# Second cross attention of a six-stage decoder on one core: scores in four row groups, two key tiles at a time

## The chip, the core and the metric

The kernel runs on one core of one Trainium2 chip. A core has five engines with their own instruction streams: TensorE (PE in the profile, its weight loads PEld), VectorE (DVE), ScalarE (ACT), GpSimd (POOL) and SyncE (SP), which here only issues transfers. They meet through semaphores; matrix products land in PSUM (eight banks of 512 floats in each of 128 partitions), all else lies in SBUF. The metric is the device time of one execution in microseconds (us).

## What is computed

Two decoder layers over 8 sequences of 56 tokens, width 256, each of self attention, cross attention over 1500 context rows per sequence, and a feed-forward part, with a layer norm behind each. The change is in layer 1's cross attention (16 heads of 16):

```python
q, k, v = proj(hs, Wq, bq), proj(at, Wk, bk), proj(at, Wv, bv)     # at: 1500 context rows
scores = clip(einsum('bhsd,bhtd->bhst', q, k) / 4, -50, 50)
scores = clip(where(attention_mask > 0.5, scores, -10000), -50, 50)
probs = softmax(scores); probs = probs / (probs.sum() + 1e-8)
ctx = einsum('bhst,bhtd->bhsd', probs, v)
delta = layernorm(clip(residual_scale, 0, 0.3) * (ctx @ Wo.T + bo)) * gamma + beta
```

The sum of the exponentials comes as a 17th column of `v` that holds ones.

## The kernel before

Six stages run one after the other: layer 0 self attention, layer 0 cross attention (about 415 to 1540 us of the span), layer 0 feed-forward, layer 1 self attention (`layer1_attention`, up to about 1654), layer 1 cross attention (`layer1_cross_attention`, about 1654 to 1857), layer 1 experts. Each is a `Block` whose engines meet at its end. While layer 0's cross attention runs, it also makes layer 1's keys (`k1_T`) and values (`v1`) in units of 250 context rows and SP stores them to HBM (lines 727 and 732).

The second cross attention takes 96 key tiles of 125 rows, 12 for each of the 8 sequences ("batch" below means one sequence). Key tile i is worked so:

- PE scores it (line 1771): four matmuls, each from 64 rows of `k_T` (4 heads; `q_heads` holds every head's query with zeros outside its own 16 rows) against 4 heads x 56 = 224 columns, into two banks. Two pairs of banks take turns. All is float32, and a float32 matmul shows as two records in the trace. The 64 rows are a row group of the array: the upper and the lower group work side by side.
- DVE clips the 125x896 scores to -50..50 into `clipped`, two buffers (line 1856).
- ACT takes the exponential with the mask as scale and bias per partition, exp(a*x + 50a - 50) with a of 0 or 1 (line 1824), into `probs`, three buffers.
- PE multiplies tile i-2 by the values (line 1755, `product`): 16 matmuls with 17-column weights in four column groups, into an accumulator bank of its own per parity of the batch.

Within a batch the end of the batch before is worked off: DVE copies the accumulator to `acc_sb` after tile 2 (`keep`, line 1863), PE turns it after tile 4 (`turn`, line 1785), DVE normalises after tile 5 (six small linked operations, lines 1875 to 1881), PE merges after tile 7 (line 1793), ACT copies out (line 1829).

SP loads keys and values by halves of a batch (six tiles): one transfer of 750 KB for `k_T` (line 1967) and one of 797 KB for `v` (line 1969). Four halves fit. The first four are issued at the start of self attention; half n waits until half n-4 has been used (`pv`). Behind each of the halves 4 to 12, SP issues one of nine transfers with the experts' weights, 5.3 MB together (`load_expert`, lines 1984 to 1994), on the same queue.

`since(engine, sem, n, lag)` waits until the semaphore's operation of tile n - lag is done. A product has lag 2 to its scores; scores wait for the clip two tiles back.

## Time and profile before

| | |
|---|---|
| median of 3 runs | 1957.03 us (1953.2 to 1959.94) |
| span of the profiled execution | 1951.2 us |
| PE / DVE / ACT / POOL busy | 94% / 69% / 58% / 50% of the span |
| busy time of lines 1771 and 1755 on PE | 102.7 and 57.9 us |
| first to last clip of the second cross attention | 1663.1 to 1828.1 us |

The page gives the profiled execution by its span; no other time of that execution is shown. The span is 5.8 us below the median and 2.0 us below the fastest timed run. Busy shares are of the whole span, over stages with different limits, so the stage that is changed has to be read by itself: its windows, its waits and its timeline.

### The profile page before, as it was taken

How to read it: one execution, taken by the hardware profiler on the slowest of the kernel's cores; microseconds unless marked ns; L12 is line 12 of the kernel's file. 1: busy time of each engine (PE TensorE's matmuls, PEld its weight loads, DVE VectorE, ACT ScalarE, POOL GpSimd, SP SyncE). 2: the span in 40 equal slices, each digit the busy share in tenths (PEclk: the TensorE clock that was granted, in tenths of full speed). 3: DMA queues.
4: the chain of work that ended last, by engine and by line, in shares of the span. 5: the costliest groups of instructions: out<-in, count | busy, mean ns of one | idle time of the engine just before them, and what ended most of it. 6: DMA issues, size and time to landing. Idle time of an engine off the chain costs nothing. (4 is left out here: it accounts for less than half of the span.)

```text
span 1951.2 us, 39271 instructions
## 1 busy us (share of the span) xinstructions
PE 1835.1 (94%) x15517; PEld 963.0 (49%) x15517; DVE 1344.5 (69%) x2353; ACT 1133.3 (58%) x1657; POOL 969.9 (50%) x1021
## 2 busy tenths in 40 slices
PE   7989999989999999999999999999999888899998
PEld 3476888855665333333333333333333456577644
DVE  1353777775667999999999999999800355567622
ACT  2170666645623777767677777777777445666411
POOL 1010455559711887878788787878878310000000
PEclk9999999988999999999999999999999999999999
DMA  6002443466674111111110110110011140466000
GB/s 223 0 2 50 119 126 114 124 167 169 182 187 133 25 21 25 25 21 17 25 25 13 25 25 15 23 25 1 2 43 34 52 129 19 142 191 165 14 0 10
DMA packets 105397, 132.23 MB, mean 68 GB/s; under 512 B 9047, under 2 KB 94875, under 8 KB 104860
## 3 DMA queue, kind: packets, MB, share of 16 engines
q1 hardware_dynamic: 104364, 128.39, 25.1%
q8 instruction: 116, 1.90, 0.4%
q10 hardware_dynamic: 864, 1.51, 0.3%
q14 instruction: 53, 0.43, 0.1%
HBM read 89.78 MB, written 38.55 MB: 66 GB/s over the span
## 5 line engine op out<-in xcount | busy, mean ns | idle before, releaser
L1140 DVE TENSOR_REDUCE c_top<-c_ps 128x1 f32<-128x500 f32 x1344 | 828.6, 672 | 84.5 <-PE c_ps L886 43.4
L805 POOL TENSOR_SCALAR c_values<-c_values 125x896 f16<-125x896 f32 x768 | 721.5, 939 | 253.9 <-ACT c_values L1356 220.5
L1356 ACT ACTIVATE c_values<-c_ps 125x896 f32<-125x896 f32 x768 | 661.0, 916 | 240.2 <-PE c_ps L963 239.9
L975 PE MATMUL c_ps<-c_values,c_total 125*32 125x448 f32 x3072 | 370.3, 553 | 1.5 <-POOL c_values L805 1.5
L886 PE MATMUL c_ps<-kx,c_qx 64*128 64x500 f16 x1152 | 313.4, 382 | 16.7 <-DVE c_top L1140 9.1
L963 PE MATMUL c_ps<-c_qx,kx 64*125 64x448 f16 x1536 | 252.0, 361 | 5.7 <-ACT c_values L1356 5.0
L886 PEld LDWEIGHTS c_ps<-kx,c_qx 64*128 64x128 f16 x1152 | 82.3, 93 | 280.9 <-DVE c_top L1140 221.4
L826 PE MATMUL c_ps<-shared_w,c_rows 128*125 128x256 f32 x768 | 181.5, 379 | 0.0
L826 PEld LDWEIGHTS c_ps<-shared_w,c_rows 128*125 128x125 f32 x768 | 143.9, 187 | 23.6
L980 PE MATMUL c_ps<-c_values 125*16 125x448 f16 x1536 | 144.0, 353 | 0.0
L1824 ACT ACTIVATE c_probs<-c_clipped,c_attend 125x896 f32<-125x896 f32 x96 | 108.3, 1136 | 55.6 <-DVE c_clipped L1856 55.6
L963 PEld LDWEIGHTS c_ps<-c_qx,kx 64*125 64x125 f16 x1536 | 110.6, 135 | 60.4 <-ACT c_values L1356 26.1
L1856 DVE TENSOR_SCALAR c_clipped<-c_ps 125x896 f32<-125x896 f32 x96 | 103.9, 1089 | 52.2 <-PE c_ps L1771 50.1
L2028 POOL MEMSET f_select<- 8x1408 f32 x1 | 1.3, 1264 | 270.6 <-POOLq L1723 270.6
L975 PEld LDWEIGHTS c_ps<-c_values,c_total 125*32 125x32 f32 x3072 | 61.3, 108 | 119.0 <-issue 104.0
L1771 PE MATMUL c_ps<-c_qheads,c_kT 64*125 64x224 f32 x768 | 102.7, 383 | 10.0 <-issue 8.7
L1334 ACT ACTIVATE c_kback<-c_ps,c_sidebk 128x250 f32<-128x250 f32 x84 | 39.3, 467 | 114.6 <-PE c_ps L944 114.6
L944 PE MATMUL c_ps<-c_rows,shared_w 128*128 128x250 f32 x384 | 103.6, 401 | 1.9 <-DMA c_rows<-in_ctx_T 1.9
L948 PE MATMUL c_ps<-shared_w,c_rows 128*125 128x256 f32 x384 | 103.7, 401 | 1.4 <-DVE c_halves L1207 1.4
L1207 DVE TENSOR_TENSOR c_halves<-c_ps,shared_rows 125x256 f32<-125x256 f32 x96 | 40.0, 422 | 91.3 <-PE c_ps L948 63.5
L753 POOL TENSOR_TENSOR c_kback<-c_kback,c_kscale 125x512 f32<-125x512 f32 x48 | 52.2, 1088 | 83.8 <-ACT c_kback L1278 83.8
L980 PEld LDWEIGHTS c_ps<-c_values 125*16 125x16 f16 x1536 | 43.1, 90 | 94.3 <-issue 93.6
(281 smaller groups left out, 2184.8 us busy)
## 6 DMA issues: line engine op xcount, KB each, us to landing
c_rows<-in_ctx_T SPq DMA_DIRECT2D x96, 250.0 KB, 3.1
kx<-k_parts SPq DMA_DIRECT2D x192, 93.8 KB, 3.6
v<-c_halves SPq DMA_DIRECT2D x48, 265.6 KB
c_v<-v SPq DMA_DIRECT2D x16, 796.9 KB
k_parts<-c_parts SPq DMA_DIRECT2D x48, 250.0 KB, 2.5
k_T<-c_kback SPq DMA_DIRECT2D x48, 250.0 KB, 5.0
c_kT<-k_T SPq DMA_DIRECT2D x16, 750.0 KB
f_wgu<-in_f_Wgu SPq DMA_DIRECT2D x2, 1408.0 KB, 18.8
```

The source lines that it names most:

```text
L805: nc.gpsimd.tensor_scalar(probs[:, n % SLOTS], expo[:, n % SLOTS], ROUND_AT, 1.0, ALU.add, ALU.mult).then_inc(s["rounded"], 1)
L826: last = nc.tensor.matmul(bank[:, j * D:(j + 1) * D], rows[:, u % 3, c, j * KP:(j + 1) * KP], kv_w[:, c, of], start=False, stop=(c == C2 - 1),
L886: nc.tensor.matmul(ring(n)[:, 0:BLOCK], qx[of, pair, q0:q0 + 128], kx[of, pair % 2, at * BLOCK:(at + 1) * BLOCK], start=True, stop=True).t ...
L944: last = nc.tensor.matmul(bank[:, 0:UNIT], side_w[:, 0, c, half * 128:(half + 1) * 128], rows[:, a, c, :], start=(c == 0), stop=(c == C2 - 1))
L948: last = nc.tensor.matmul(bank[0:KP, 0:D], rows[:, a, c, half * KP:(half + 1) * KP], side_w[:, 1, c, :], start=(c == 0), stop=(c == C2 - 1))
L963: last = nc.tensor.matmul(ps[0:KP, 4 + 2 * (n % 2) + a, 0:TOKENS], kx[of, pair % 2, keys], qx[of, pair, :], start=True, stop=True)
L975: nc.tensor.matmul(ps[32 * g:32 * g + 32, 3, 0:TOKENS], total[:], expo[:, n % SLOTS, g % 2, :], start=(at == 0), stop=False, skip_group_ch ...
L980: last = nc.tensor.matmul(ps[32 * g:32 * g + HD, 3, 0:TOKENS], v_steps[:, n % KT, h * HD:(h + 1) * HD], probs[:, n % SLOTS, g % 2, :], sta ...
L1140: nc.vector.tensor_reduce(top[:, pair % 2, tile, at:at + 1], ring(n)[:, 0:BLOCK], AX.X, ALU.max)\
L1356: nc.scalar.activation(expo[:, n % SLOTS], ps[0:KP, 4 + 2 * (n % 2):6 + 2 * (n % 2), 0:TOKENS], ACT.Exp, scale=UNSCALE, bias=LN255).then_i ...
L1824: nc.scalar.activation(probs[:, i % 3], clipped[:, i % 2], ACT.Exp, scale=attend[:, 0, at], bias=attend[:, 1, at]).then_inc(s["exp"], 1)
L1856: nc.vector.tensor_scalar(clipped[:, i % 2].rearrange("p (c n) -> p c n", c=C2), ps[0:KP, 2 + 2 * (i % 2):4 + 2 * (i % 2), 0:TOKENS], -50. ...
```

## The change

1. **Scores in four row groups, two tiles together.** A row group is now 32 rows (2 heads), a matmul has 2 x 56 = 112 columns, and a tile takes eight. `score_two(m)` scores tiles 2m and 2m+1 in two passes: in the first, groups 0 and 1 work on tile 2m and groups 2 and 3 on tile 2m+1, in the second the tiles are swapped. PE waits on its own semaphore `half_scored` between the passes. Three pairs of banks take turns in place of two (`BUFFERS`), so the two accumulators become one (bank 6) and the turned rows have one bank (7). Both tiles are reported together. Products lag by four tiles at the pair's start (`product(2m-4)`, `product(2m-3)` behind `score_two(m)`).
2. **Mask in the clip's bound.** The clip's upper bound is a value per partition, `attend[:, 1, n]`, 50 for a kept row and -50 for a masked one; the exponential has neither scale nor bias operand.
3. **Buffers and places.** `clipped` has three buffers, `probs` four. `keep` moves from DVE to ACT (after the exponential of tile 2), `turn` stands behind tiles 6 and 7, `normalise` behind clip 8, `merge` behind tiles 10 and 11.
4. **Stored halves contiguous.** `k1_T` is kept in HBM as 16 blocks of 128 x 2 x 750, `v1` as 16 blocks of 125 x 6 x 272, so one partition's share of a half is one run (6000 and 6528 bytes; before, runs of 3000 and 1088 bytes).
5. **Experts loaded in self attention.** All nine transfers follow the first four halves in `layer1_attention`; the buffers for them are made earlier.

```diff
+    for i in range(EXPERT_LOADS):                       # layer1_attention, SP
+        load_expert(sp, k, d, k.experts_loaded, i)
...
-    load(n)                                             # layer1_cross_attention, SP
-    if n - 4 < EXPERT_LOADS:
-        load_expert(sp, k, d, s["experts"], n - 4)
+    sp.wait_ge(s["pv"], (n - 3) * HALF_TILES)
+    load_half(sp, k, n)
...
+                def score(n, group, c):
+                    b, i = divmod(n, TILES)
+                    half, at = divmod(i, HALF_TILES)
+                    of, heads = slice(32 * group, 32 * group + 32), slice(2 * group, 2 * group + 2)
+                    to = 2 * T * (2 * (group // 2) + c)
+                    return nc.tensor.matmul(
+                        bank(n, group % 2)[:, to:to + 2 * T].rearrange("p (h t) -> p h t", h=2),
+                        k_T[of, b % 2, half, c, at * KP:(at + 1) * KP],
+                        q_heads[of, c, heads, b * T:(b + 1) * T], start=True, stop=True)
+
+                def score_two(m):
+                    n = 2 * m
+                    b, i = divmod(n, TILES)
+                    if i % HALF_TILES == 0:
+                        pe.wait_ge(k.half_loaded[2 * (b % 2) + i // HALF_TILES], 32 * (b // 2 + 1))
+                    since(pe, s["clip"], n + 1, BUFFERS)
+                    for swapped in range(2):
+                        for c in range(C2):
+                            score(n + swapped, 0, c)
+                            score(n + swapped, 1, c)
+                            score(n + 1 - swapped, 2, c)
+                            last = score(n + 1 - swapped, 3, c)
+                        if swapped == 0:
+                            last.then_inc(s["half_scored"], 1)
+                            pe.wait_ge(s["half_scored"], m + 1)
+                    last.then_inc(s["scored"], 2)
...
+                for m in range(TWOS):
+                    b, i = divmod(2 * m, TILES)
+                    score_two(m)
+                    if m >= 2:
+                        product(2 * m - 4)
+                        product(2 * m - 3)
+                    if i == 6 and b > 0:
+                        turn(b - 1)
+                    if i == 10 and b > 0:
+                        merge(b - 1)
...
-                    nc.scalar.activation(probs[:, i % 3], clipped[:, i % 2], ACT.Exp,
-                                         scale=attend[:, 0, at], bias=attend[:, 1, at]).then_inc(s["exp"], 1)
+                    nc.scalar.activation(probs[:, n % PROBS], clipped[:, n % CLIPPED], ACT.Exp)\
+                        .then_inc(s["exp"], 1)
+                    if i == 2 and b > 0:
+                        keep(b - 1)
...
+                    dve.wait_ge(s["scored"], n - n % 2 + 2)
+                    since(dve, s["exp"], n, CLIPPED)
+                    nc.vector.tensor_scalar(clipped[:, n % CLIPPED].rearrange("p (a n) -> p a n", a=2),
+                                            ps[0:KP, 2 * (n % BUFFERS):2 * (n % BUFFERS) + 2, 0:TOKENS], -50.0,
+                                            attend[:, 1, n:n + 1], ALU.max, ALU.min).then_inc(s["clip"], 1)
...
-    k.k1_T = nc.dram_tensor("k1_T", (D, KEYS), F32).ap()
-    k.v1 = nc.dram_tensor("v1", (KEYS, H * (HD + 1)), F32).ap()
+    k.k1_T = nc.dram_tensor("k1_T", (2 * B, 128, C2, HALF), F32).ap()
+    k.v1 = nc.dram_tensor("v1", (2 * B, KP, HALF_TILES, H * (HD + 1)), F32).ap()
```

## Rows read from the trace of the kernel before

**Rows 1.** The page's 40 slices of the span: granted PE clock, in tenths.
```profile
PEclk9999999988999999999999999999999999999999
```
**Rows 2.** Windows: stretch, its length, each engine's busy us (instructions), PEclk, DMA share, GB/s.
```profile
1674.70:1755.00 80.30, 71.56 (x1718) 53.21 (x1720) 50.26 (x64) 47.98 (x46) 0.00 (x0) 0.94 0.68 200
1755.00:1829.00 74.00, 73.63 (x1890) 55.54 (x1888) 56.13 (x75) 52.62 (x51) 0.00 (x0) 1.00 0.43 120
```
**Rows 3.** Groups of 1662 to 1829: busy us, mean ns | idle before, releaser; last the tile view.
```profile
L1824 ACT ACTIVATE c_probs<-c_clipped,c_attend 125x896 f32<-125x896 f32 x95 | 107.1, 1136 | 55.3 <-DVE c_clipped L1856 55.2
...
L1755 PE MATMUL c_ps<-c_probs,c_v 125*17 125x56 f32 x3010 | 56.9, 217 | 1.9 <-ACT c_probs L1824 1.9
...
L1856 DVE TENSOR_SCALAR c_clipped<-c_ps x96: 1072/1092/1093, 1663.1 to 1828.1; 125x896 f32<-125x896 f32 x96
```
**Rows 4.** Waits between 1663 and 1830: who waited for whom, us in total, times, longest.
```profile
DVE c_clipped L1856 <- PE c_ps L1771: 50.1, 74, 4.4
```
**Rows 5.** Timeline of tiles without disturbance: start us, length, engine, line, operation.
```profile
1663.07 2.09 DVE L1856 TENSOR_SCALAR c_clipped<-c_ps 125x896 f32<-125x896 f32 x2 [1.91 <-PE c_ps L1771]
1664.22 0.67 PEld L1771 LDWEIGHTS c_ps<-c_qheads,c_kT 64*125 64x125 f32 x8 [0.78 <-DVE c_clipped L1856]
...
1671.14 0.59 PE L1755 MATMUL c_ps<-c_probs,c_v 125*17 125x56 f32 x32
...
1671.66 1.02 PE L1771 MATMUL c_ps<-c_qheads,c_kT 64*125 64x224 f32 x8
...
1672.62 0.59 PE L1755 MATMUL c_ps<-c_probs,c_v 125*17 125x56 f32 x32
1672.73 1.09 DVE L1856 TENSOR_SCALAR c_clipped<-c_ps 125x896 f32<-125x896 f32 x1 [0.38 <-PE c_ps L1771]
```
**Rows 6.** Timeline where the batch before is turned and normalised.
```profile
1797.55 1.08 PE L1785 MATMUL c_ps<-ident,c_acc 128*56 128x128 f32 x8
...
1798.56 1.02 PE L1771 MATMUL c_ps<-c_qheads,c_kT 64*125 64x224 f32 x8
...
1800.64 0.24 DVE L1875 RECIPROCAL c_sums<-c_ps 56x16 f32<-56x16 f32 x1
...
1802.13 2.07 DVE L1856 TENSOR_SCALAR c_clipped<-c_ps 125x896 f32<-125x896 f32 x2
```
**Rows 7.** Timeline of DVE: the first clip of batches 1, 2, 3 and 4.
```profile
1681.77 1.09 DVE L1856 TENSOR_SCALAR c_clipped<-c_ps 125x896 f32<-125x896 f32 x1 [0.58 <-PE c_ps L1771]
...
1711.87 1.09 DVE L1856 TENSOR_SCALAR c_clipped<-c_ps 125x896 f32<-125x896 f32 x1 [0.44 <-PE c_ps L1771]
...
1731.05 1.09 DVE L1856 TENSOR_SCALAR c_clipped<-c_ps 125x896 f32<-125x896 f32 x1 [0.38 <-PE c_ps L1771]
...
1752.90 1.09 DVE L1856 TENSOR_SCALAR c_clipped<-c_ps 125x896 f32<-125x896 f32 x1 [0.38 <-PE c_ps L1771]
```
**Rows 8.** Timeline of a half that comes late, and of scores after it.
```profile
1684.62 9.82 SPq L1984 DMA_DIRECT2D f_wgu<-in_f_Wgu  x1
...
1689.26 1.26 PE L1771 MATMUL c_ps<-c_qheads,c_kT 64*125 64x224 f32 x8 [4.06 <-issue]
...
1705.76 1.86 PE L1771 MATMUL c_ps<-c_qheads,c_kT 64*125 64x224 f32 x8
```
**Rows 9.** Groups of other stages that are near to what is new.
```profile
L1356 ACT ACTIVATE c_values<-c_ps 125x896 f32<-125x896 f32 x768 | 661.0, 916 | 240.2 <-PE c_ps L963 239.9
...
L413 DVE TENSOR_SCALAR a_kT<-a_ps,a_bqk 128x448 f32<-128x448 f32 x16 | 10.9, 684 | 38.2 <-PE a_ps L345 38.2
...
L163 PE MATMUL a_ps<-a_kT,a_qheads 128*112 128x112 f32 x128 | 15.3, 263 | 0.4 <-DVE a_qheads L1635 0.4
```
**Rows 10.** Self attention: blocked issues in SP's timeline, and SP's wait view.
```profile
1583.03 8.86 SPq L1967 DMA_DIRECT2D c_kT<-k_T  x1
...
1593.05 8.91 SPq L1967 DMA_DIRECT2D c_kT<-k_T  x1
...
SPq L1527 <- PEq L1527: 49.3, 1, 49.3
```

More of the change, by code:

```diff
@@ L1745, in _ @@
                 pe.wait_ge(s["zero"], 1)
-                def product(b, parity, i):
-                    n = b * TILES + i
-                    since(pe, s["exp"], n, 0)
-                    if i == 0:
-                        since(pe, s["acc_sb"], b, 2)
-                    for n in range(4):
-                        for g in range(4):
-                            h = 4 * n + g
-                            last = nc.tensor.matmul(acc(parity)[32 * g:32 * g + HD + 1, n * T:(n + 1) * T],
-                                                    v[:, parity, i, h, :],
-                                                    probs[:, i % 3, column(h) * T:(column(h) + 1) * T],
-                                                    start=(i == 0 and n == 0), stop=True, skip_group_check=True)
-                    last.then_inc(s["pv"], 1)
@@ L1761, in tile @@
-                def tile(b, parity, i):
-                    n = b * TILES + i
-                    if i % HALF_TILES == 0:
-                        pe.wait_ge(k.half_loaded[2 * parity + i // HALF_TILES], 32 * (b // 2 + 1))
-                    if n == 0:
-                        pe.wait_ge(s["q_heads"], C2)
-                    since(pe, s["clip"], n, 2)
-                    for c in range(C2):
-                        for a in range(2):
-                            of, heads = slice(64 * a, 64 * a + 64), slice(4 * a, 4 * a + 4)
-                            last = nc.tensor.matmul(
-                                ps[0:KP, 2 + 2 * (i % 2) + a, c * 4 * T:(c + 1) * 4 * T].rearrange(
-                                    "p (h t) -> p h t", h=4),
-                                k_T[of, parity, c, i * KP:(i + 1) * KP], q_heads[of, c, heads, bass.ds(b * T, T)],
-                                start=True, stop=True)
-                    last.then_inc(s["scored"], 1)
-                    if n >= 2:
-                        product(*before(n - 2))
@@ L1780, in turn @@
-                def turn(b, parity):
-                    pe.wait_ge(s["acc_sb"], b + 1)
-                    since(pe, s["ctx_out"], b, 2)
-                    for n in range(4):
-                        last = nc.tensor.matmul(ps[0:T, parity, n * 128:(n + 1) * 128],
-                                                acc_sb[:, n * T:(n + 1) * T], k.ident[:], start=True, stop=True)
+                pe.wait_ge(s["q_heads"], C2)
+                def score(n, group, c):
[7 more added lines that the diff above has]
+                        q_heads[of, c, heads, b * T:(b + 1) * T], start=True, stop=True)
@@ new lines, in product @@
+                def product(n):
+                    b, i = divmod(n, TILES)
+                    pe.wait_ge(s["exp"], n + 1)
+                    if i == 0 and b > 0:
+                        pe.wait_ge(s["acc_sb"], b)
+                    for a in range(4):
+                        for g in range(4):
+                            h = 4 * a + g
+                            last = nc.tensor.matmul(acc[32 * g:32 * g + HD + 1, a * T:(a + 1) * T],
+                                                    v[:, b % 2, i, h, :],
+                                                    probs[:, n % PROBS, column(h) * T:(column(h) + 1) * T],
+                                                    start=(i == 0 and a == 0), stop=True, skip_group_check=True)
+                    last.then_inc(s["pv"], 1)
@@ L1787, in turn, with merge @@
+                def turn(b):
+                    pe.wait_ge(s["acc_sb"], b + 1)
+                    if b >= 1:
+                        pe.wait_ge(s["ctx_out"], b)
+                    for a in range(4):
+                        last = nc.tensor.matmul(ps[0:T, 7, a * 128:(a + 1) * 128],
+                                                acc_sb[:, a * T:(a + 1) * T], k.ident[:], start=True, stop=True)
                     last.then_inc(s["turned"], 1)
-                def merge(b, parity):
+                def merge(b):
@@ L1796, in merge @@
                     last.then_inc(s["merged"], 1)
-                sequences(pe, tile, ((4, turn), (7, merge)), (lambda: product(*before(KT - 2)),
-                                                              lambda: product(*before(KT - 1))))
+                for m in range(TWOS):
[8 more added lines that the diff above has]
+                        merge(b - 1)
@@ L1800, in _ @@
+                for n in range(KT - 4, KT):
+                    product(n)
+                turn(B - 1)
+                merge(B - 1)
                 pe.wait_ge(s["ctx_out"], B)
```

132 lines of the change are left out of this document (60 added, 72 removed).

## The prediction

> **What bounds it now.** The chain that ended last covers only the last stage, so I went by stage: slices, windows, then groups, waits and timeline of the changed loop. The loop runs from the first clip at 1663.1 to the last at 1828.1, 165.1 us for 96 tiles [rows 3]. In its second part PE is busy 73.6 of 74.0 us at clock 1.00, DVE 56.1, ACT 52.6 [rows 2]: PE bounds it. DVE's idle time is ended by PE's scores, 50.1 us of it [rows 4]. A tile takes PE 0.52 us for a product and 0.96 us for scores, 1.48 together [rows 5]. A batch without trouble takes 19.18 us (1711.87 to 1731.05); one took 30.10 and one 21.85 [rows 7]. These two lose 10.9 + 2.7 = **13.6 us**. The cause is seen in rows 8: an expert transfer of SP blocks the queue for 9.8 us behind a half, the next half is late, PE idles 4.1 us until an "issue" (a DMA's semaphore), and then scores run at a lower clock, 1.86 for 1.02 us; the first part of the loop has clock 0.94 and 200 GB/s, the second 1.00 and 120 [rows 1, 2].
>
> **Experts in self attention: -13.6 us.** The four first halves are issued there, 10.0 us apart when the queue is full (1583.03, 1593.05), so they end near 1614. Then SP waits 49.3 us for the stage's end, from about 1603 to 1652.5 [rows 10]. Nine experts' transfers, 5.3 MB, at the 200 GB/s of rows 2 take 27 us and end near 1641: 11 us of cover. If the cover fails, only late landing remains, and the loop asks for its fifth half about 13 us after it starts. I book nothing for it. In the loop SP is moved past nothing: it has the halves alone. Each of the two disturbed batches should become a plain one.
>
> **Halves contiguous: 0.** The halves now take 10.0 us each in a full queue [rows 10]. In the new loop the first load starts when product 5 is done, about 13 us in, and twelve at 10.0 us end at 133 us; the tile that needs the last one is reached at about 133 us (below). So with no gain at all they are just in time, and longer runs should only help. The stores in layer 0's cross attention keep their number and bytes, with fewer runs for v: booked at 0, between -1 and +1 us.
>
> **Scores: what one pass takes.** A group's record with 224 columns streams 0.187 us at the full clock: 8 records in 4 rounds take 1.02 us including the last record's length of 0.35 (224 x 2 columns at 2.4 GHz) [rows 5], so the first weight load shows (0.10 us), the later ones are hidden, and two groups run side by side. With 112 columns a round streams 0.093 us, and a 125-column weight load no longer hides with certainty. Bounds: 0.093 (streaming only), and 0.133 (rows 9: 128 records of 112 columns with 112-column weights, one group at a time, 15.3 us, 0.119 each with fills, times 125/112). I take 0.11, since the fills in that row are not in a round. The last record's length is 0.26 (263 ns at 112 columns) [rows 9]. A pass: first load 0.10, stagger of four groups 0.02, three further rounds 0.33, last record 0.26: **0.71 us**. PE's own wait between the passes shows nowhere; the nearest is the first clip's end (1663.07 + 1.09 = 1664.16) to PE's load (1664.22), 0.06 us [rows 5]; bounds 0.02 and 0.2. Behind this wait stand the second pass, two products and, through `scored`, both clips. Two passes: 0.71 + 0.06 + 0.71 = **1.48 us**, and 0.04 to the clip (1671.66 + 1.02 = 1672.68, the clip at 1672.73).
>
> The Trainium skill (TensorE: Matmul & The Clock Gate, Part 3: Packing small matmuls) has four row groups with 512 columns at 3.07 times the speed of one. By that alone, 16 records of 0.093 take 0.49 us a pass before the drain, where my sum has 0.54; the forecast would move by some 5 us down.
>
> **The new bound is a ring, not PE.** `score_two(m)` waits for clip 2m-2 (three buffer pairs, both of its tiles needed), and clip 2m waits for both passes. So two tiles cost clip, 0.06, 1.48, 0.04. The clip: now 1.09 [rows 3]; with a per-partition operand, row L413 takes 0.684 for 448 elements, 0.217 above 448/0.96 ns, while the present clip is 0.156 above 896/0.96 ns. So +0.06: **1.15**; lower bound 1.09. The ring: 1.15 + 0.06 + 1.48 + 0.04 = **2.73 us for two tiles**. Against it: PE has 1.40 until products can start (the last scores start at 1.22, plus 0.18: the 0.28 between the last scores and the product's start in rows 5, less 0.09 of streaming), then 0.52 + 0.38 for two products, 2.30. DVE has 2 x 1.06 = 2.1 (two clips in a row take 2.09 now, so the second starts after 1.00). ACT has exponentials without the operands: 0.92 in row L1356 against 1.14 now [rows 3, 9], 1.9 for two. All three fit below 2.73, so ACT's gain and DVE's moved copy are worth nothing in the ring. A longer lag of the products costs one more tile pair at the end, where only the last product is behind the last exponential as before: 0.
>
> **Batch ends.** The turn takes PE 1.01 us (1797.55 to 1798.56) [rows 6]; 2.30 + 1.01 - 2.73 delays the ring by 0.6. Normalising takes DVE 1.5 (1800.64 to 1802.13) [rows 6] and now stands between clip 8 and clip 9: clip 10 starts 1.5 + 1.06 after clip 8's end in place of 1.58, so +1.0. `keep` on ACT meets the first product of a batch within 0.1. Together **1.65 us** at each of 7 batch ends. The accumulator of one bank is behind this.
>
> **The sum.** First to last clip: 47 pairs x 2.73 = 128.3, plus 7 x 1.65 = 11.6, plus 1.06 for the last tile: 141.0 us against 165.1. Gain 24.1. The first clip comes 0.45 later (1.52 in place of 1.07), the last exponential is shorter by 0.2. **Net -23.9 us.** Of this 13.6 is the stalls; the rest is 8 x 1.3, as a batch is 6 x 2.73 + 1.65 = 18.0 against 19.2. The last half is needed at tile 90: 45 x 2.73 + 6 x 1.65 = 133 us. The span becomes 1951.2 - 23.9 = 1927.3; the median lies 5.8 above the span, so 1957.0 - 23.9 = **1933.1 us**. Own bounds: a round 0.093 to 0.133 moves the pair by -0.10 to +0.14 (-5 to +7 us), the own wait -2 to +7, the clip's operand -3 to 0: 1922 to 1947.
>
> **Rivals.**
> - *Four groups are no faster than needed* (no change). If a group's next weights load only after its stream ends, a round is 0.093 + 0.10, a pass +0.26, a pair 3.26: 47 x 3.26 + 7 x 1.0 + 1.1 = 161.3; with the first clip 1 us later the gain is 3 us, 1954. Against it: in rows 5 three rounds fit into 1.02 - 0.35 - 0.10 = 0.57, 0.19 each, which is streaming alone, in the same row group. The same time comes if four streams share what two have now. Chance 0.10. It is what the Trainium skill says (same page and part): a weight load overlaps running matmuls only where the row group differs; rows 5 disagree, with 0.19 us a round and not 0.29.
> - *PE's clock falls in the ring* (slower). PE would now have a drain in every pair, and the loop before ran at half clock after a wait: scores 1.86 [rows 8]. At half clock a pass is about 0.17 + 0.02 + 0.57 + 0.44 = 1.20, a PE round of work for two tiles about 3.9, 47 x 3.9 + 8 = 191: 1933 + 50 = 1983 if it lasts. It decides from half of the loop on. Against it: waits of 0.4 us, not 4, and the page's slices fall to 8 in only a few places of a span in which PE stops briefly everywhere [rows 1]. Chance 0.06, taken at 1970.
> - *Halves still late.* If longer runs made a half take 12 us, the last lands at 13 + 144 = 157 in place of 133: 1957. It decides above 10.1 us a half. Nothing in the rows speaks for slower runs. Chance 0.04, at 1948.
> - *The pass is shorter than I think* (rounds at 0.093, own wait 0.02, clip 1.09): 47 x 2.5: 1922, and some overlap at the batch ends: 1918. Chance 0.06.
> - *The change does not take hold*: the ring may leave batches at 19.2 us, so that only the stalls go: 1943. This is within the range; chance 0.08, the two passes then at 1.68 us.
>
> **Numbers.** Forecast 1933 with 0.66 (own range 1922 to 1947). 8 in 10 and the bounds of the costs need 1918 to 1953. A measurement can tell about 0.3%, 6 us. Faster: 0.66 + 0.08 + 0.06 + 0.03 of late halves, and a little of the first rival: 0.85. Same: 0.08. Slower: 0.07.
>
> **What would show it.** Right: no idle time of over 1 us before PE's scores; batches near 18.0 us, all alike; clip pairs 1.06 apart and then 1.67; the score group's last record 0.71 us after a pass starts; clip mean 1.15, exponential 0.92; the last expert transfer landed before 1650. Wrong: rounds of 0.19, PEclk below 0.9 in the loop, a batch with a step of several us (late half), or self attention longer than before.

## The result, and the profile after

| | before | after |
|---|---|---|
| median of 9 runs each | 1957.03 us (1949.5 to 1964.51) | 1944.26 us (1939.06 to 1950.93) |
| ratio, 95% interval | | 0.9941 (0.992 to 0.9961) |
| profiled execution, its span | 1953.2, 1951.2 us | 1939.06, 1937.3 us |
| first to last clip | 1663.1 to 1828.1: 165.1 us | 1657.8 to 1812.4: 154.6 us |
| batches, first clip to first clip | 18.7 30.1 19.2 21.8 19.2 19.2 19.2 | 19.5 20.4 18.9 19.0 20.8 19.6 19.8 |
| last clip to the end | 123.0 us | 124.9 us |

The change makes the kernel faster by 0.4 to 0.8%; 1.2% was forecast (1933 us). The sign is right and the time lies in the range, but only about half of the gain is there. The medians differ by 12.8 us. The profiled spans differ by 13.9: the loop gives 10.5, an earlier first clip 5.3, the tail takes 1.9. The 5.3 us are not the change's: in the profiles of all these kernels the first clip stands anywhere between 1655.8 and 1669.7. So from here on the loop's own length is compared. The profiled execution of the kernel after is the fastest of its nine runs, 5.2 us below their median, with a mean granted clock of 0.986 where the others have 0.977 to 0.985; its loop may be on the short side.

The page of the kernel after, clock slices, groups and the instruction queue of part 3:

```profile
PEclk9999999989999999999999999999999999899999
...
q8 instruction: 122, 2.00, 0.4%
...
L1891 DVE TENSOR_SCALAR c_clipped<-c_ps,c_attend 125x896 f32<-125x896 f32 x96 | 105.9, 1144 | 42.3 <-PE c_ps L1735 42.3
...
L1839 ACT ACTIVATE c_probs<-c_clipped 125x896 f32<-125x896 f32 x96 | 91.0, 949 | 64.0 <-DVE c_clipped L1891 57.0
...
L1735 PE MATMUL c_ps<-c_qheads,c_kT 32*125 32x112 f32 x1536 | 70.9, 298 | 20.4 <-DVE c_clipped L1891 14.1
```

Against [rows 3]: the clip went from 1.09 to 1.14 us, the exponential from 1.14 to 0.95, and scores from 102.7 us of PE to 70.9. PE now waits for the clip, 14.1 us, which it did not before: the ring that the prediction describes is there (scores wait for the clips of the pair before, and the clips wait for the scores). Windows of the loop (columns as in [rows 2]): its start, the part in which halves are loaded, and the end, where all have landed:

```profile
1655.00:1673.60 18.60, 14.46 (x371) 11.47 (x368) 11.10 (x11) 10.65 (x12) 0.00 (x0) 0.72 0.01 3
1673.60:1790.30 116.70, 94.75 (x3489) 76.22 (x3486) 84.67 (x102) 69.30 (x83) 0.00 (x0) 1.00 0.46 167
1790.30:1813.00 22.70, 19.88 (x766) 16.24 (x766) 18.70 (x28) 14.07 (x17) 0.00 (x0) 1.00 0.02 4
```

Matmul records per us (the count behind PE's busy time, over the length) are 29.9 while halves come in at 167 GB/s, and 33.7 when none does. The clock is full in both; at the start it is 0.72.

Timeline of two undisturbed tiles of after:

```profile
1798.76 2.21 DVE L1891 TENSOR_SCALAR c_clipped<-c_ps,c_attend 125x896 f32<-125x896 f32 x2 [0.56 <-PE c_ps L1735]
...
1799.97 1.50 PE L1735 MATMUL c_ps<-c_qheads,c_kT 32*125 32x112 f32 x32 [0.36 <-DVE c_clipped L1891]
...
1801.39 0.98 PE L1766 MATMUL c_ps<-c_probs,c_v 125*17 125x56 f32 x64
1801.53 2.21 DVE L1891 TENSOR_SCALAR c_clipped<-c_ps,c_attend 125x896 f32<-125x896 f32 x2 [0.56 <-PE c_ps L1735]
```

Pair to pair is 1801.53 - 1798.76 = **2.77 us**, where the prediction has 2.73; both passes take 1.50, where it has 1.48. The ring is as it was worked out. What is not is this, in the same kernel, while a half is loading:

```profile
1736.95 0.70 PE L1735 MATMUL c_ps<-c_qheads,c_kT 32*125 32x112 f32 x15 [0.36 <-DVE c_clipped L1891]
1738.62 0.18 PEld L1735 LDWEIGHTS c_ps<-c_qheads,c_kT 32*125 32x125 f32 x1 [1.15 <-issue]
1738.62 1.12 PE L1735 MATMUL c_ps<-c_qheads,c_kT 32*125 32x112 f32 x17 [0.97 <-issue]
...
1739.67 0.82 PEld L1766 LDWEIGHTS c_ps<-c_probs,c_v 125*17 125x17 f32 x64
```

The 15 records and the 17 are two passes of 16, so PE stops **between the fifteenth and the sixteenth record of one pass**, the two records of its eighth and last matmul. No semaphore wait stands there in the code, so "issue" here is nothing that another engine or a half holds back. The pair is then 4.06 long in place of 2.77 (the next clips start at 1735.75 and 1739.81). Eleven such stops lie between 1673.6 and 1790.6, at any instruction of a score pass or product, and none in the last 22 us. They measure 0.76 to 1.73 us from the start of one PE instruction (weight loads counted) to the start of the next; below, a stop is such a step of over 0.75 us that no wait for another engine explains. In the DMA records of the instruction queue (q8: 122 packets, 2.00 MB, so 16 KB each) one packet comes about every 4.0 us in the loop, once per 256 PE instructions on average, and all eleven stops end 2.3 to 2.9 us after such a packet's start. The packet ahead of the stop shown starts at 1735.91, 5.25 us behind the one before it: it came late. That isn't so of each: of the six stops of over 1.1 us, three follow packets that came 4.75 to 5.25 us behind the one before, three follow packets at 3.69 to 4.00.

The wait view of 1650 to 1820 adds them up:

```profile
DVE c_clipped L1891 <- PE c_ps L1735: 42.3, 41, 2.5
PE c_ps L1735 <- DVE c_clipped L1891: 14.1, 28, 1.3
PEld c_ps L1735 <- PE c_ps L1735: 12.8, 48, 0.4
PEld c_ps L1735 <- issue: 12.5, 24, 1.2
PEld c_ps L1766 <- issue: 11.3, 16, 1.7
...
PE c_ps L1766 <- issue: 8.4, 11, 1.5
```

The third row is the wait between the passes, 48 of them at 0.27. The "issue" rows of PEld cover also short turns from one kind of work to the next; the long ones are the stops.

### The profile page after: what moved, and what is told of

Read it like the earlier page. It is cut to its first block and busy times, and to the rows that moved or that the text cites. A ratio compares the mean times of both kernels' runs of the same rounds, so it can differ in the third digit from the quotient of the medians.

```text
span 1937.3 us, 40808 instructions
## 1 busy us (share of the span) xinstructions
PE 1805.5 (93%) x16285; PEld 949.8 (49%) x16285; DVE 1345.0 (69%) x2345; ACT 1116.3 (58%) x1665; POOL 967.1 (50%) x1021
## 5 line engine op out<-in xcount | busy, mean ns | idle before, releaser
L968 PEld LDWEIGHTS c_ps<-c_qx,kx 64*125 64x125 f16 x1536 | 111.1, 135 | 60.1 <-ACT c_values L1361 25.7
L1891 DVE TENSOR_SCALAR c_clipped<-c_ps,c_attend 125x896 f32<-125x896 f32 x96 | 105.9, 1144 | 42.3 <-PE c_ps L1735 42.3
L1839 ACT ACTIVATE c_probs<-c_clipped 125x896 f32<-125x896 f32 x96 | 91.0, 949 | 64.0 <-DVE c_clipped L1891 57.0
L1735 PE MATMUL c_ps<-c_qheads,c_kT 32*125 32x112 f32 x1536 | 70.9, 298 | 20.4 <-DVE c_clipped L1891 14.1
```

The costliest lines, as they stand in the source:

```text
L968: last = nc.tensor.matmul(ps[0:KP, 4 + 2 * (n % 2) + a, 0:TOKENS], kx[of, pair % 2, keys], qx[of, pair, :], start=True, stop=True)
L1839: nc.scalar.activation(probs[:, n % PROBS], clipped[:, n % CLIPPED], ACT.Exp)\
L1891: nc.vector.tensor_scalar(clipped[:, n % CLIPPED].rearrange("p (a n) -> p a n", a=2), ps[0:KP, 2 * (n % BUFFERS):2 * (n % BUFFERS) + 2, 0: ...
```

## The experiments

The explanation to be tested, called theory S: PE's instruction stream is denser now (192 instructions, weight loads counted, per two tiles in place of 160), and while halves are loaded the next block of instructions comes late. Its rivals: the layout of the halves, a late half, the clock, the work at the batch ends, or row groups that never were worth what the sum said. A single run can lie some 7 us from a kernel's median (before: 1949.5 to 1964.51 around 1957.03), so the loop and its batches tell more. Beside the times stands that of the kernel before, measured together with them. Loops, batches and stops are those of one profiled execution each.

**No loads in the loop.** Four halves stay in place and are used again.

```diff
-                for n in range(4, 2 * B):
-                    sp.wait_ge(s["pv"], (n - 3) * HALF_TILES)
-                    load_half(sp, k, n)
```

> The loop of the second cross attention leaves out its twelve later loads of keys and values, so batches 2 to 7 compute with the rows of batches 0 and 1. The changed kernel's loop (first to last clip) takes 154.6 us; eleven gaps of about 1 us stand in PE's stream, each ended by 'issue' and each just behind the start of an instruction fetch, all of them while the halves are being loaded. Theory S (PE's own instructions come late, because their fetch shares the DMA engines with the halves): the gaps go, batches are 18.2 us as the undisturbed steps add up, the loop about 146 us, with some 3 us of low clock at its start left. Rival D (PE's stream is too dense for the fetch whatever else runs: 192 PE instructions in 2.77 us in place of 160 in 2.95): the gaps stay, loop 153 to 155. Rival R (the gaps are the ring's own waits, drawn as issue): no change, 153 to 155.

1934.17 us (before: 1963.16); loop 146.3, batches 18.6 19.4 18.2 18.2 18.7 18.5 18.4. The window 1670 to 1805:

```profile
1670.00:1805.00 135.00, 114.70 (x4362) 93.33 (x4350) 105.73 (x131) 84.56 (x101) 0.00 (x0) 1.00 0.02 4
```

32.3 matmul records per us, where after has 29.9 beside its loads: 154.6 - 146.3 = 8.3 us of the loop went with the loads, though no half was ever late (in after each is in place 11.9 to 14.0 us before its first tile). Some of the 8.3 is the clock, which is low for 6.8 us at the start here and for 10.2 in after. Of the stops one is left, 1.5 us inside a product at 1680.25, with no load anywhere near and a packet that came on time (4.33 us behind the one before, 2.6 ahead of the stop's end). So the loads bring most of the stops, not all. A plain batch of 18.2 is the 18.0 of the prediction.

**The old layout in HBM** (`k1_T` as rows of all keys, `v1` as rows of 272, the halves cut out of them again).

```diff
-    sp.dma_start(k_T[:, parity, half], k.k1_T[n])
+    sp.dma_start(k_T[:, parity, half], k.k1_T.rearrange("(c p) n -> p c n", p=128)[:, :, n * HALF:(n + 1) * HALF])
```

> Part 4 of the change undone alone: keys and values stand in HBM as before, so a half comes in runs of 3000 and 1088 bytes. If long runs hold the instruction fetch up on the engines they share (a v run now takes 0.248 us where it took 0.048), the gaps become fewer or shorter, loop 148 to 151. If it is the share of time that the five engines are busy (6.2 us a half now, 7.2 with short runs), the gaps become more, loop 155 to 160. By the prediction the loop stays within 1 us of 154.6 either way, as no half is late.

1947.99 us; loop 156.3, of which the first batch has 22.0 at a clock that stays low for longer (17.1 us, after: 10.2). The other batches are 20.4 18.9 19.0 20.6 18.8 20.3, the same as after's within 0.8: part 4 is worth nothing that one profile can tell.

**Half of the products left out** (heads 8 to 15 are not multiplied by the values; the accumulator starts at 1.0 in place of 0).

```diff
-                    for a in range(4):
+                    for a in range(2):
```

> Only heads 0 to 7 are multiplied with the values (8 of the 16 matmuls of each product are left out), so two tiles take 128 PE instructions in place of 192 and PE 0.45 us less. If the gaps come from how fast PE uses up its instructions, most of them go (8 us) and the turn of a batch fits better (0.45 us less at 7 batch ends, 3 us): loop about 144 us. If the gaps have nothing to do with that, only the turn is won: about 151 us. Either way a plain pair of tiles stays at 2.77 us, since the ring of clip and scores bounds it and not PE's work.

With less work it got **slower**: 1970.96 us, loop 181.0, batches of 22.6 to 24.6. Window and timeline:

```profile
1663.00:1724.00 61.00, 52.40 (x961) 41.80 (x962) 36.13 (x38) 29.75 (x35) 0.00 (x0) 0.51 0.28 103
```
```profile
1691.39 2.48 PE L1735 MATMUL c_ps<-c_qheads,c_kT 32*125 32x112 f32 x32 [0.40 <-DVE c_clipped L1891]
...
1693.80 0.95 PE L1766 MATMUL c_ps<-c_probs,c_v 125*17 125x56 f32 x32
```

The clock is at its half level, 1.2 GHz, for the first 61 us and again in later stretches (mean 0.61 over the loop): both passes take 2.48 for 1.50. PE waits for the clip in each pair, and with half of the products these waits were a larger part of it when the clock fell. This says nothing on S; it shows that the prediction's clock rival is a real cliff, and that after stands not far from it.

**The same, with PE kept busy by two filling matmuls per product** (f16, 256 columns, in a corner of a bank that nothing reads).

```diff
+                    for _ in range(2):
+                        nc.tensor.matmul(ps[:, 6, 4 * T:4 * T + 256], k.ident_h[:],
+                                         bcast(k.ident_h[:].unsqueeze(1), [128, 2, 128]),
+                                         start=False, stop=True, skip_group_check=True)
```

> As the run with half the products (heads 0 to 7 only), with two f16 matmuls of 256 columns added to each product, written to columns that nobody reads: PE streams as long as in the full kernel, with 136 PE instructions for two tiles in place of 192. The run without the filling had PE at half clock for most of its loop (181.0 us). If thin PE work was the cause of that, the clock stays at full here and the loop is 143 to 150 us; gaps from late instructions should be fewer than in the full kernel (15 of over 0.75 us). If something else in that edit slowed it, the loop stays near 181.

1935.48 us (before: 1955.76); loop **147.1**, batches 18.9 and then six of 18.6, though all halves are loaded. The stretch of the loads:

```profile
1676.00:1786.50 110.50, 105.29 (x2524) 70.47 (x2518) 85.49 (x107) 69.91 (x83) 0.00 (x0) 1.00 0.48 175
```

PE is busy for 105.3 of 110.5 us, the loads are there (175 GB/s, after: 167), and no stop is. What is different from after is 136 instructions per two tiles in place of 192 (22.8 matmul records per us). So beside these loads, of halves alone, the stops also need a dense stream.

**The old loop, with 8 tiny matmuls added to each product,** so 192 instructions per two tiles as after.

```diff
+                    for _ in range(8):
+                        nc.tensor.matmul(ps[0:32, 6 + parity, 400:408], k.ident_h[:, 0:32], k.ident_h[:, 0:8],
+                                         start=False, stop=True, skip_group_check=True)
```

> The old loop with the experts in self attention (loop 151.4, no gap of over 0.75 us after its start), with eight tiny f16 matmuls (8 columns, 16 PE instructions) added to each product, whose results nobody reads: 192 PE instructions for two tiles, as in the changed kernel, in place of 160. Tiny matmuls cost PE about 0.2 to 0.5 us a tile by themselves, evenly: batches 21.5 to 25 without gaps. If density alone brings gaps, they appear here too, over 0.75 us and ended by issue, where the tile time is below some 3.2 us for two; with slower tiles there may be none, as 192 in 3.4 us is 56 a us.

1965.14 us (before: 1956.66); loop 168.3, batches 20.3 21.3 21.9 21.3 21.3 21.3 21.3 against 19.2 without them, but no stop of over 0.75 us once the loop runs, and only one of 0.5. The stretch of the loads:

```profile
1684.00:1810.00 126.00, 125.69 (x3473) 98.17 (x3476) 85.63 (x114) 79.67 (x76) 0.00 (x0) 1.00 0.46 154
```

The added matmuls cost their own time on a PE that is the bound, and the pair grows to 3.55 us with them. So the count per tile isn't what matters but the count per us: 27.6 records per us are fed beside the loads with next to no stop. After's plain pairs ask for 96 records in 2.77 us, 34.7 per us, and those are not.

**The value load over all DMA engines** (125 partitions cut into 112 and 13).

```diff
-    sp.dma_start(v[:, parity, tiles].rearrange("p t h e -> p t (h e)"), k.v1[n]).then_inc(k.half_loaded[n % 4], 16)
+    for rows in (slice(0, 112), slice(112, KP)):
+        sp.dma_start(v[rows, parity, tiles].rearrange("p t h e -> p t (h e)"), k.v1[n][rows])\
+            .then_inc(k.half_loaded[n % 4], 16)
```

> Each transfer of v is cut into one of 112 partitions and one of 13. 125 partitions go over few DMA engines (about 123 GB/s for v alone in the kernel before, where 16 busy ones move 250 and more); 112 should go over 16. A half then lands in about 5 us in place of 9 and no engine is busy for long. Theory S: the fetch finds free engines, the gaps become fewer, loop 147 to 151 us. If only the amount moved counts, or the density of PE's stream, no change: 153 to 155. If a full width of engines holds the fetch up more strongly, it gets longer.

A half takes 5.4 to 7.2 us from its first DMA packet to its last, where most of after's take 8.7 to 9.5, and the kernel is slower: 1975.2 us (before: 1963.16), loop 186.3, batches 19.6 32.6 23.1 23.3 26.9 21.9 22.0. Timeline, PE's and then SP's:

```profile
1683.29 0.88 PE L1766 MATMUL c_ps<-c_probs,c_v 125*17 125x56 f32 x56
1687.82 0.39 PE L1766 MATMUL c_ps<-c_probs,c_v 125*17 125x56 f32 x8 [3.64 <-issue]
1688.14 2.27 PE L1735 MATMUL c_ps<-c_qheads,c_kT 32*125 32x112 f32 x28
```
```profile
1678.71 0.33 SPq L1974 DMA_DIRECT2D c_kT<-k_T  x1
1679.09 0.87 SPq L1976 DMA_DIRECT2D c_v<-v  x2
```

The half is issued from 1678.71 on and its last packet ends at 1685.1. PE stops inside a product for 3.6 us, and the instruction packet ahead of the stop's end starts at 1684.99, as the half gets through, 6.9 us behind the packet before. Seven stops of over 2 us lie in this loop, each ends 2.3 to 2.8 us after a packet's start, and those packets come 6.7 to 9.9 us behind the one before. The clock falls after the stop (2.27 us for 28 records), for 30.7 us in its longest stretch, and its mean over the loop is 0.81; the added time is stops and low clock together. So where all engines are kept busy for 5 us and more the instruction packets come several us late, and where they aren't by about one us or not at all. (The keys run over all engines in after too, but for 2 to 3 us only, with a DMA share of 0.82 from 1673.7 to 1675.9.) By the Trainium skill (DMA: Bandwidth & Descriptors, Why a DMA increments its semaphore by 16 and not by 1) a transfer gets the largest number of engines up to 16 that divides the outer size of both its sides, so five for 125 partitions and 16 for 112. The trace agrees: while a value load runs alone in after (1676.5 to 1682) the DMA share is 0.34, near five of 16; with the split (1682.4 to 1685) it is 0.92.

**Experts in self attention alone** (part 5 on the kernel before).

```diff
+                for i in range(EXPERT_LOADS):                       # self attention, SP
+                    load_expert(sp, k, d, k.experts_loaded, i)
...
-                    if n - 4 < EXPERT_LOADS:                        # cross attention, SP
-                        load_expert(sp, k, d, s["experts"], n - 4)
```

> The kernel before with part 5 of the change alone: the experts' nine transfers move to self attention. By the prediction the two disturbed batches (30.1 and 21.8 us) become plain ones of 19.2, the loop goes from 165.1 to 151.5 and the time falls by 13.6 us, ratio 0.993. Rival: the old loop also waits for its own instructions while halves are loaded, only hidden in the two bad batches; then some batch stays above 20 us and less than 10 us are won. If it gives about as much as the whole change did (ratio 0.9941), the four row groups brought nothing net.

1944.44 us, ratio **0.9939 (0.9919 to 0.9958)**, the whole gain of the change. Loop 151.4, batches 18.6 and then six of 19.2: 165.1 - 151.4 = 13.7, and 13.6 was forecast. The stretch of the loads, with PE at 112.00 of 112.00 us, 25.7 matmul records per us and no stop:

```profile
1685.00:1797.00 112.00, 112.00 (x2874) 84.81 (x2872) 84.93 (x112) 79.21 (x75) 0.00 (x0) 1.00 0.50 166
```

**The change without part 5** (experts back behind the halves).

```diff
-                for i in range(EXPERT_LOADS):                       # self attention, SP
-                    load_expert(sp, k, d, k.experts_loaded, i)
...
+                    if n - 4 < EXPERT_LOADS:                        # cross attention, SP
+                        load_expert(sp, k, d, k.experts_loaded, n - 4)
```

> Part 5 of the change undone alone: the experts' transfers are again behind the halves 4 to 12 in this loop. With the row groups, the queue holds 3.0 MB for six tiles of 9 us at first, more than 250 GB/s. The late halves come back (two batches of 25 to 30 us) and the expert transfers, which use all 16 engines, hold the instruction fetch up more than the halves do: loop 175 to 195. If contiguous halves had taken the lateness away, the loop would stay near 155 to 160.

1957.39 us beside 1956.66 of before: no difference that one run can tell, and the loop is longer, 175.0 against 165.1, with batches 18.5 29.0 18.9 26.4 19.4 19.7 25.8. PE's timeline has the stop of the split load again, here behind a half and an expert transfer that were issued from 1669.57 to 1670.7:

```profile
1674.14 0.88 PE L1766 MATMUL c_ps<-c_probs,c_v 125*17 125x56 f32 x56
1679.34 0.39 PE L1766 MATMUL c_ps<-c_probs,c_v 125*17 125x56 f32 x8 [4.32 <-issue]
1679.66 1.85 PE L1735 MATMUL c_ps<-c_qheads,c_kT 32*125 32x112 f32 x20
```

The instruction packet there comes 7.7 us behind the one before it. No half is late here: each has landed 11.2 us or more before its first tile. In these profiles the four row groups gain more from having the experts out of the loop (20.4 us) than the old loop does (13.7).

**The mask back in the exponential** (part 2 undone).

```diff
-                                         .then_inc
+                                         scale=attend[:, 0, n:n + 1], bias=attend[:, 1, n:n + 1]).then_inc
```

> Part 2 of the change undone alone: the mask is again scale and bias of the exponential, and the clip has two constants. By the ring the clip's 0.05 us (1.143 against 1.092) are won in each of 47 pairs, 2.4 us, and the exponential's 0.19 us more costs nothing, since ACT has 2 x 1.1 us in 2.77: loop about 152. If ACT's part lies in the way, the loop is 155 or longer.

1946.62 us (before: 1955.76), loop 160.2. The clip is 1.08 and a plain pair 2.71, 0.06 less than after, as the ring wants it, and the exponential takes 1.13:

```profile
L1840 ACT ACTIVATE c_probs<-c_clipped,c_attend 125x896 f32<-125x896 f32 x96 | 104.4, 1127 | 53.4 <-DVE c_clipped L1893 42.8 <-PE c_ps L1766 10.5
```

Yet the loop of this profile has seven stops and five stretches of low clock (30.6 us together, against after's one of 10.2), which take more than the 2.8 us that 47 pairs give. Whether part 2 raises or lowers the chance of such stretches, one profile can't say, and what part 2 is worth stays open.

**Batch ends spread, and PE kept warm at the start.** The turn goes behind two tile pairs, normalising behind three clips, and five f16 matmuls without a use follow the first two score passes each.

```diff
-                    if i == 6 and b > 0:
-                        turn(b - 1)
+                    if m in WARM:                                   # WARM = {0: 5, 1: 5}
+                        keep_busy(nc, k, ps[:, 7, :], WARM[m])
+                    if i in (4, 6) and b > 0:
+                        turn(b - 1, (i - 4) // 2)
...
-                    if i == 8 and b > 0:
-                        normalise(b - 1)
+                    if i in (9, 11) and b > 0:
+                        normalise(b - 1, (i - 9) // 2)
+                    if i == 1 and b > 1:
+                        normalise(b - 2, 2)
```

> The changed kernel, full result, with the batch's end cut up: half the turn behind tiles 4 and 5, half behind 6 and 7; two of the six normalising operations each behind clips 9, 11 and 1 of the next batch, where DVE waits 0.63 us anyway; the merge one batch later. And ten f16 matmuls that keep PE busy while the first two pairs wait for their clips. If the ring is the bound and the turn (+0.6) and the normalising (+1.0) are put on top of it, a batch falls from 18.2 by 1.3 to 1.6 us (loop 154.6 to about 143), and with no low clock at the loop's start another 3 us go: 140 to 144, and the median 12 to 15 us below the changed kernel's. Rival: the gaps from late instructions grow where the ring is faster, and a third of this is lost. Rival: the ring had slack there, no change, 152 to 155.

1942.22 us, ratio 0.9929 (0.9905 to 0.9952); loop 152.7, batches **16.8** 19.3 19.3 19.4 23.0 18.8 20.1. The first batch has no loads beside it for most of its length and no low clock, and six pairs of 2.77 are 16.6. The others lose it to eleven stops and one stretch of low clock of 10.2 us at 1743.6. Making the ring shorter is worth little while the stream is held up.

**Halves loaded in thirds,** each as soon as its two tiles are free, so that the transfers are spread.

```diff
-                    sp.wait_ge(s["pv"], (n - 3) * HALF_TILES)
-                    load_half(sp, k, n)
+                    for part in range(3):
+                        sp.wait_ge(s["pv"], (n - 4) * HALF_TILES + 2 * part + 2)
+                        load_piece(sp, k, n, part)
```

> The changed kernel, full result, with each half of keys and values loaded in three pieces of two tiles, each piece as soon as the two tiles that it overwrites are used. The same bytes, runs of 1000 and 2176 bytes, but a piece keeps the five engines of v busy for about 2.2 us at a time and not 6.2. If a late instruction fetch is one that came behind a long transfer, the gaps shrink: loop 154.6 to 147 to 150. If only the share of busy time counts, the loop stays at 153 to 156; the run with v cut over more engines at once went the other way (186), so more transfers may also cost, 157 to 165.

1944.93 us, ratio 0.9936 (0.9911 to 0.9962). In the profile the loop is 151.4, with a first batch of 22.0 (low clock for 17.1 us) and then 18.6 18.8 18.2 20.0 18.6 18.8: the six batches beside loads take 113.0 us in place of after's 118.5. Two stops are left. The whole program's time doesn't show the gain.

**Both together.** The edits of the last two.

> The same even loads with the batch's end cut up and the warm start of the earlier run (loop 152.7: its first batch, before the loads, took 16.8 us and the others about 19.3). If even loads let the fetch through, the batches come near 16.8 and the loop to 135 to 142, the fastest of all: ratio 0.985 to 0.988. If PE's instructions come at a fixed rate while anything is loaded (1188 PE instructions a batch in 19.3 us, some 61 a us), the batches stay at 19 and the loop above 150.

**1937.78 us** (before: 1956.66), ratio **0.9901 (0.9876 to 0.9927)**: the fastest kernel of the study; it is faster than before, and by its ratio 0.4% faster than after (0.9941), whose interval it overlaps (0.992 to 0.9961). Loop 142.7, batches 16.8 18.3 19.3 18.2 18.6 18.0 17.8. Windows, beside loads and without:

```profile
1667.00:1790.00 123.00, 107.40 (x3879) 85.04 (x3880) 95.71 (x113) 78.67 (x93) 0.00 (x0) 1.00 0.52 159
1790.00:1809.00 19.00, 17.38 (x700) 14.05 (x696) 15.57 (x21) 12.55 (x15) 0.00 (x0) 1.00 0.02 4
```

31.5 matmul records per us beside the loads against 36.8 without: some stops are left, four of 0.76 to 1.35 us.

## Why the prediction was half right

- **Experts: -13.6 us.** The number is right: alone the move gives 13.7 in the loop. The cause that the prediction gives for it is wrong, though. It has the half behind an expert transfer come late, and reads the "issue" that ends PE's idle time as that half's semaphore [rows 8]. But "issue" stands for nothing that the profile shows, and in the kernel before no half is late: by the semaphores each of the twelve has landed 7.5 to 22.7 us before its first tile. Halves start at tiles 12, 18, 24 and so on. The records of line 1771, eight to a tile (windows of that line alone: PE, PEld, PEclk, DMA share, GB/s), put PE's stops elsewhere:

```profile
1660.00:1689.20 29.20, 15.11 (x120) 10.40 (x121) 1.00 0.41 114
1660.00:1703.80 43.80, 23.12 (x172) 15.38 (x172) 0.96 0.53 146
1660.00:1748.80 88.80, 50.81 (x368) 33.52 (x369) 0.94 0.59 171
```
```profile
1703.84 1.11 PE L1771 MATMUL c_ps<-c_qheads,c_kT 64*125 64x224 f32 x4 [2.09 <-issue]
...
1748.88 1.02 PE L1771 MATMUL c_ps<-c_qheads,c_kT 64*125 64x224 f32 x8 [2.59 <-issue]
```

  They come at tile 15, in the middle of tile 21 (172 records are 21.5 tiles), and at tile 46. Each ends 2.4 to 2.6 us after an instruction packet (1686.72, 1701.28, 1746.52) that comes 8.5, 10.9 and 9.7 us behind the one before it. They look like the stops of after, here beside transfers over all the engines, and they were in the old loop all along. Idle times of 4.1, 2.1 and 2.6 us and 10.2 us of half clock behind them (5.1 lost) add up to 13.8, about what the move gives back. So the -13.6 came true because the measured loss was booked whole, whatever its cause; as far as the reasoning goes, that is luck. With the stops seen for what they are, the term for the row groups would have had a rival. The cover of 11 us was there and more: the last issue ends at 1624, and SP then waits 22.6 us for the stage's end, as SP's timeline and its wait view show; 49.3 before [rows 10].

```profile
1615.93 8.22 SPq L1999 DMA_DIRECT2D f_wd<-in_f_Sd  x3
```
```profile
SPq L1532 <- PEq L1532: 22.6, 1, 22.6
```

- **Halves contiguous: 0.** Right (old layout: same batches). A half in the loop takes about 8.9 us from its first packet to its last, some 3 for the keys and 6.4 for the values, which overlap a little, and none is late.
- **The ring: 2.73 us for two tiles.** Right to 0.04: clip 1.14 (1.15), the passes 1.50 (1.48), the clip's start 0.06 behind (0.04). Four row groups are as fast as the sum had them: the later records of one row group start 0.11 us apart (the first at 1800.167, then 1800.276 and 1800.386), as booked. With it the reading of [rows 5] is borne out that stood against the Trainium skill (TensorE: Matmul & The Clock Gate, Part 3: Packing small matmuls) in the first rival; by that page's rule a pass would take some 0.97 us, as the rival has it, and it takes 0.70. The price of an operand on the clip is 0.05 (0.06), and the exponential is 0.95 (0.92).
- **Batch ends: 1.65 us.** Near. After's pairs with a turn take 1.07 + 2.28, 0.6 more, and normalising adds 0.85 (1.0); a batch without a stop is 18.2 for 18.0. DVE's timeline of one:

```profile
1691.34 1.15 DVE L1891 TENSOR_SCALAR c_clipped<-c_ps,c_attend 125x896 f32<-125x896 f32 x1 [2.09 <-PE c_ps L1735]
1692.41 0.24 DVE L1876 RECIPROCAL c_sums<-c_ps 56x16 f32<-56x16 f32 x1
...
1693.90 3.25 DVE L1891 TENSOR_SCALAR c_clipped<-c_ps,c_attend 125x896 f32<-125x896 f32 x3
```

- **"The new bound is a ring, not PE": the step that failed.** The sum set PE's work (2.30 us) against the ring and found room, as if work were all that PE needs. The ring gives 18.2 us a batch only if PE isn't held up between two instructions; after has eleven such stops in its loop. The term "the rest is 8 x 1.3" (10.3 us for the row groups) was booked in full: without loads it is 151.4 - 146.3 = 5.1 (most of what is missing there is the low clock at the start and the pair's 0.04, below), and with them the loop is 3.2 longer than with the experts' move alone, one profile of each. The two ratios, 0.9941 and 0.9939, say that the row groups, the mask and the layout together bring nothing that these runs can tell.
- **The loop's account.** Forecast 141.0; + 47 x 0.04 = 1.9 for the pair; + about 3 for the first pairs at half clock; + 8.3 beside the loads: 154.2, and 154.6 was measured. The first three give 145.9 where the loop without loads took 146.3; the fourth is the measured difference between the two loops, so it checks nothing by itself.
- **The start.** The first two score passes stand alone, with no product to fill PE, and the clock falls:

```profile
1659.03 1.99 PE L1735 MATMUL c_ps<-c_qheads,c_kT 32*125 32x112 f32 x32 [1.35 <-DVE c_clipped L1891]
1662.29 2.48 PE L1735 MATMUL c_ps<-c_qheads,c_kT 32*125 32x112 f32 x32 [1.27 <-DVE c_clipped L1891]
```

  The prediction booked 0.45 for the later first clip and nothing for this: the longer lag of the products costs a second pair without one. In the kernel with five useless matmuls behind each of the first two pairs' scores the scores that follow take 1.50 both times.
- **The rivals.** The clock rival is not what after does in its loop (1.00 from 1673.6 on), but the experiments with half the products, with the split load and with the mask put back all fell into it, and after itself at its start (0.72 until 1673.6); 0.06 was low for a loop that is this near. "The change does not take hold" gives the time that was measured (1943), with a mechanism that wasn't there: pairs of 2.93 all through (2.73 and 0.20 for the longer passes); instead plain pairs are 2.77 to 2.85, and stops of 0.76 to 1.73 come on top of some. That the time falls on this rival's is luck. "Four groups are no faster" is false. No half was late.

**What stays open.** The loads and the density of the stream are shown to bring the stops. That a stop is a late block of instructions is inferred. It rests on four things: all but one of after's stops fall between instructions that have nothing to wait for (that one, at 1764.78, begins as a wait for a clip and outlasts it by 0.6); of eleven one is left when the loads go; none is left when the stream is thinner beside the same loads; and the eleven of after, the seven long ones of the split load and the three of the kernel before all end 2.3 to 2.9 us after the start of an instruction packet, where one comes only every 4 to 5 us. The long stops, of over 2 us, follow packets that came 5.8 to 10.9 us behind the one before; of the shorter ones many follow packets that came no later than usual. What happens in those 2.3 to 2.9 us isn't seen (the packet's own record is mostly 0.9 to 1.6 long), and neither is how a load holds the packets up, nor why one stop of 1.5 us is there without any load.

## What to carry to other kernels

When an edit turns few long matmuls into many short ones, work out PE's instructions per microsecond beside its busy time, and look at what the DMA engines do in that stage: an "issue" gap in the middle of a group of matmuls with no wait in the code is the mark of it. Before such a gap is called a late transfer, count the tiles up to it and see whether one that starts a new transfer's data stands there; in the kernel before none did. Before booking the gain of a restructured loop, make the cheap part of the change alone; here moving nine transfers out of the loop was all of it. And spread loads over the loop, in pieces, before making them faster: a faster load can take more from the loop than a slower one.

## What was unexpected of the hardware

PE stopped in straight code where nothing in the code makes it wait, as if it ran dry of instructions: at 22.8 and 25.7 matmul records per us beside halves at 175 and 166 GB/s there was no stop, at 27.6 beside 154 GB/s one of 0.5 us, and where plain pairs ask for 34.7 beside 167 GB/s eleven of 0.76 to 1.73 us. Beside transfers over all DMA engines PE sat idle for up to 4.4 us, and there the old loop stopped too, for up to 4.1 us. The Trainium skill (Runtime: NRT & Kernel Launch, Instruction fetch mechanics) has blocks of 16 KB with 256 instructions, fetched by the sequencer's own DMA queue and hidden behind the issue of instructions. The trace agrees on the blocks (122 of 16 KB, one per 256 PE instructions on average in the loop). On the hiding the measurement decides, if the stops are late blocks as argued above: it holds nearly throughout without loads, and not beside them.

Less work made PE slower: with half of the products the passes went from 1.50 to 2.48 us, and two filling matmuls per product brought the loop from 181.0 down to 147.1 us. And halves that take 5.4 to 7.2 us in place of about 8.9 made the kernel slower: 1975.2 against its own before of 1963.16 by single runs, a ratio of 1.006 where after has 0.994.
